# One block for all stages behind the filter, with each stage's weights and first inputs prepared in the end of the stage ahead

**Trace summary.** How to read it: one execution, slowest core, us unless ns; L and a number is a source line. 1 busy time by engine, 2 the same in 40 slices (tenths; PEclk the granted TensorE clock), 3 DMA queues, 4 the chain that set the end, 5 groups by cost and what they waited for, 6 DMA issues and landing times.

```text
span 3120.8 us, 43156 instructions
## 1 busy us (share of the span) xinstructions
PE 2795.7 (90%) x16148; PEld 2121.5 (68%) x16148; DVE 1797.0 (58%) x3401; ACT 1425.6 (46%) x2322; POOL 800.5 (26%) x615
## 2 busy tenths in 40 slices
PE   2588888886994999993999999999999999999998
PEld 1245555544773777783887878777877787777897
DVE  3588988884863666664343435353535352555665
ACT  1233333332652443433555555555555555544554
POOL 0045565564883111111010101010101010111122
PEclk9799999998996999996999999999999999999999
DMA  1111111002431111103010104241324033569441
GB/s 46 37 32 48 43 41 40 27 27 73 143 121 64 35 41 40 40 28 134 1 41 14 41 14 155 95 162 34 136 96 165 29 127 107 180 220 302 133 136 55
DMA packets 167085, 257.82 MB, mean 83 GB/s; under 512 B 12083, under 2 KB 135941, under 8 KB 157712
## 3 DMA queue, kind: packets, MB, share of 16 engines
q1 hardware_dynamic: 166928, 255.73, 24.7%
HBM read 188.59 MB, written 67.11 MB: 82 GB/s over the span
## 4 chain that ended last, share of the span: by engine, by line
PE 49%; DMA 1%; DVE 1%; ACT 1%; issue 0%; SPq 0%; POOL 0%; POOLq 0%; ACTq 0%
PE t_pg L89 7%; PE t_pg L91 7%; PE t_pg L90 7%; PE t_pH L89 4%; PE t_pH L91 4%; PE t_pH L90 4%; PE t_pH L1243 4%; PE t_pH L1245 4%; PE t_pH L1244 4%; PE t_pT L1862 2%; PE t_pT L1895 2%; DMA t_base<-base_rows_dram 1%; PE t_pT L1854 0%; PE t_pT L268 0%; PE t_pT L1879 0%
## 5 line engine op out<-in xcount | busy, mean ns | idle before, releaser
L1220 DVE TENSOR_TENSOR t_gp_lo<-t_gp_lo_whole,t_gp_hi 128x512 fp32r<-128x512 f32 x512 | 413.6, 809 | 738.8 <-ACT t_gp_hi L1215 737.1
L1210 ACT ACTIVATE t_gp_lo_whole<-t_pg,t_b 128x512 f32<-128x512 f32 x384 | 262.8, 684 | 430.4 <-PE t_pg L91 424.4
L89 PE MATMUL t_pg<-t_hp_hi,t_w_lo 128*128 128x512 f32 x1024 | 409.7, 400 | 0.0
L90 PE MATMUL t_pg<-t_hp_lo,t_w_hi 128*128 128x512 f32 x1024 | 406.1, 397 | 0.0
L91 PE MATMUL t_pg<-t_hp_hi,t_w_hi 128*128 128x512 f32 x1024 | 406.0, 396 | 0.0
L1215 ACT ACTIVATE t_gp_hi<-t_gp_lo_whole 128x512 fp32r<-128x512 f32 x512 | 324.1, 633 | 16.3
L1243 PE MATMUL t_pH<-t_w_hi,t_gp_lo 128*128 128x256 f32 x1024 | 291.7, 285 | 0.0
L1245 PE MATMUL t_pH<-t_w_hi,t_gp_hi 128*128 128x256 f32 x1024 | 288.1, 281 | 0.0
L1244 PE MATMUL t_pH<-t_w_lo,t_gp_hi 128*128 128x256 f32 x1024 | 287.7, 281 | 0.0
L89 PEld LDWEIGHTS t_pg<-t_hp_hi,t_w_lo 128*128 128x128 f32 x1024 | 193.3, 189 | 50.6 <-ACT t_gp_lo_whole L1210 8.4
L91 PEld LDWEIGHTS t_pg<-t_hp_hi,t_w_hi 128*128 128x128 f32 x1024 | 193.3, 189 | 47.6
(11 more groups left out here) (269 smaller groups left out, 5459.7 us busy)
## 6 DMA issues: line engine op xcount, KB each, us to landing
t_tw<-expert_rows_dram SPq DMA_DIRECT2D x64, 1024.0 KB, 7.3
t_xres<-x_after SPq DMA_DIRECT2D x32, 512.0 KB, 5.4
t_base<-base_rows_dram SPq DMA_DIRECT2D x64, 256.0 KB, 7.5
batch_weights<-t_mw SPq DMA_DIRECT2D x64, 256.0 KB, 2.3
t_raw<-batch_weights SPq DMA_DIRECT2D x128, 128.0 KB, 5.9
hy_x<-u_dram SPq DMA_DIRECT2D x16, 512.0 KB, 4.0
hy_x<-u_dram SPq DMA_DIRECT2D x8, 1024.0 KB, 5.8
x_after<-hy_zy SPq DMA_DIRECT2D x8, 1024.0 KB, 4.3
```

The source lines that it names most:

```text
L89: pe.matmul(out, w_lo, x_hi, start=start, stop=False)
L90: pe.matmul(out, w_hi, x_lo, start=False, stop=False)
L1210: act.activation(self.g[s], self.pg[s][:, :], ACT.Gelu_apprx_tanh, bias=bias).then_inc(self.g_done, 1)
L1220: dve.tensor_tensor(self.gp[s][1][:, :], self.g[s], self.gp[s][0][:, :].bitcast(F32), ALU.subtract).then_inc(self.lo_done, 1)
```

**Timings so far.**

| what | us |
|---|---|
| median of 3 runs | 3125.96 (3123.36 to 3129.58) |
| the profiled execution, its own time | 3122.54 |
| its span in the profile | 3120.8 |
| TensorE busy in the span | 2795.7 (90%) |
| VectorE busy | 1797.0 (58%) |
| ScalarE busy | 1425.6 (46%) |
| GpSimd busy | 800.5 (26%) |
| mean granted TensorE clock | 0.958 of full speed |

**Computes.**

```python
x = x + _layernorm(_L0_attn_ref(_layernorm(x), ...))   # long convolution by FFT: the "filter" stage (hy)
x = x + _layernorm(_L0_ffn_ref(_layernorm(x), ...))    # channel mix (cm): r * (relu(xk Wk)^2 Wv)
x = x + _layernorm(_L1_attn_ref(_layernorm(x), ...))   # linear attention (la), then three MLP levels (t)
x = x + _layernorm(_L1_ffn_ref(_layernorm(x), ...))    # gated mix of 8 experts' weights, one MLP per sequence (t)

# inside _L1_attn_ref
x = x + _linear_attn_with_memory(layernorm(x, ln1_g, ln1_b), wq, wk, wv, wo)
h = layernorm(x, ln2_g, ln2_b)
for l in range(LEVELS):
    h = gelu(h @ cms_w1[l] + cms_b1[l]) @ cms_w2[l] + cms_b2[l]
return x + h
```

**Patch.** The two later stages become generators in the same block as the first two. Every engine's stream hands over from one to the next at marked points (`yield`), so that parts of the next stage stand ahead of the last parts of the present one. `load_weights`, its barriers and the barriers and semaphore clears between the stages are gone; a few waits on the former stage's semaphores stand in their place. To fit SBUF and PSUM, the tiles lie in shared regions (`Room`), and an unsplit value now lies in the memory of its own low half (`twins`): in linear attention this holds for the weights and for `hf`, whose `take` waits on the former block's value products (`v_mm`). Only level 0's weights are split in linear attention's end; those of levels 1 and 2 are loaded behind its last store and split during the first batch's phases. Some semaphores are merged, and the last expert-mixing visits are placed at other phases.

```diff
 # linear attention
+        for n, src in (("q", wq), ("k", wk), ("v", wv), ("o", wo)):
+            sp.dma_start(flat(w_raw[n]), src).then_inc(w_loaded, 16)
...
+        front.load(sp, 0, 0)
+        front.load(sp, 0, 1)
+        yield
...
         def take(p, par):
             i = 2 * p + par
-                wait(act, hlo_done, i)
+            wait(act, v_mm, 2 * i)
...
+        act.wait_ge(w_loaded, W_COUNT)
+        for n in "qkvo":
+            act.activation(flat(w[n][0]), flat(w_raw[n]), ACT.Identity).then_inc(whi_done, 1)
+        yield
+        take(0, 0)
+        yield
...
+        for b in range(2):
+            front.stats(dve, 0, b)
+        yield
+        front.norm(dve, 0, 0)
+        for n, name in enumerate("qkvo"):
+            dve.wait_ge(whi_done, n + 1)
+            dve.tensor_tensor(flat(w[name][1]), flat(w_raw[name]), flat(w[name][0]).bitcast(F32),
+                              ALU.subtract).then_inc(wlo_done, 1)
+        yield
+        low(0, 0)
+        yield
...
+        pe.wait_ge(cm["xT_done"], NBLK)
+        turn(0, 0)
+        yield
+        pe.wait_ge(wlo_done, 4)
+        feature_major(0, 0, "q", q_mm)
...
+        yield from rounds(pe, NBLK, body)
+        yield
+        output(END - 1, 1, TT - 1)
+        project_out(END - 1, 1)
+        yield
 # levels and experts
-        load_weights(nc, "tl", ..., split)
+        def level_high(l, k):
+            act.wait_ge(l_loaded[l], 32)
+            ...
+            act.activation(hi, raw_, ACT.Identity).then_inc(lhi_done, 1)
+
+        for k in range(4):
+            if k == 2:
+                yield
+            level_high(0, k)
+        yield
+
+        act.wait_ge(la["v_mm"], 2 * NBLK)
+        act.wait_ge(small_loaded, SMALL_COUNT)
+        take(0, 0, 0)
+        high(0, 0, 0)
+        yield
...
+                    if p == 0 and f < 4 and (l, b) in ((0, 1), (1, 0)):
+                        level_high(1 if b else 2, f)
...
+        for k in range(4):
+            if k == 2:
+                yield
+            level_low(0, k)
+        yield
+        for b in range(2):
+            front.stats(dve, 0, b)
+            front.norm(dve, 0, b)
+        dve.memset(ones[:, :], 1.0).then_inc(ones_done, 1)
+        yield
+        halves(0, 0)
+        yield
...
+        pe.wait_ge(la["s_ev"], PG * TT * NBLK)
+        front_turn(0, 0)
+        yield
+        pe.wait_ge(ones_done, 1)
+        pe.wait_ge(la["m_ev"], (2 * TT - 1) * NBLK // 2)
+        front_turn(0, 1)
...
 # program: TensorE's stream (the other engines' streams are interleaved in the same way)
             def _(pe):
+                c, l, e = (s["tensor"](pe) for s in (cm, la, le))
                 hy["tensor"](pe)
-                cm["tensor"](pe)
-        linear_attention(nc, xs[1], mid, consts, ...)
-        levels_and_experts(nc, xs[1], mid, xs[2], out, hT, mw, consts, ...)
+                next(c)
+                next(l)
+                next(c)
+                next(l)
+                next(l)
+                next(l)
+                next(l)
+                next(e)
+                next(l)
+                next(e)
```

More of the change, by code:

```diff
@@ L77, in rest, with more @@
             self.step(p, 1)
-        for p, par in self.after[:len(self.after) - leave]:
-            self.step(p, par)
+        self.more(len(self.after) - leave)
+    def more(self, k):
+        for _ in range(k):
+            self.step(*self.after.pop(0))
 def skewed(eng, n, ahead, behind, body):
@@ L144, in twins @@
     def twins(self, name, shape):
[L146 removed]
+        at = self.room.at
         lo = self.sb(name, shape, F32R)
@@ new lines, in tensor, with body @@
+        feature_major(0, 0, "k", k_mm)
+        for m in range(2):
+            token_values(0, 0, m)
+        for m in range(2):
+            turn_keys(0, 0, m)
+        pe.wait_ge(cm["kr_done"], NBLK)
+        pe.wait_ge(cm["sig_done"], NBLK)
+        pe.wait_ge(cm["z_done"], NBLK)
+        def body(p, par, first, last):
+            nxt = after(p, par)
+            prv = None if first else before(p, par)
+            scores(p, par, 0)
+            if not last:
+                turn(*nxt)
+            if prv:
+                output(*prv, TT - 1)
+            add_state(p, par, 0)
+            scores(p, par, 1)
+            output(p, par, 0)
+            add_state(p, par, 1)
+            if not last:
+                feature_major(*nxt, "q", q_mm)
+            scores(p, par, 2)
+            if prv:
+                project_out(*prv)
+            output(p, par, 1)
+            add_state(p, par, 2)
+            if not last:
+                feature_major(*nxt, "k", k_mm)
+            scores(p, par, 3)
+            if not last:
+                token_values(*nxt, 0)
+                token_values(*nxt, 1)
+            output(p, par, 2)
+            add_state(p, par, 3)
+            if not last:
+                turn_keys(*nxt, 0)
+                turn_keys(*nxt, 1)
@@ L1186, in __init__ @@
             self.gp.append((ph.sb(f"gp_hi{n}", [P, BLK], F32R), lo))
-        self.pg = [ph.ps(f"pg{n}", [P, BLK]) for n in range(RING)]
+        self.pg = banks
         self.mm = ph.sem("hid_mm")
@@ new lines, in levels_and_experts, with level @@
+    ph = Phase(nc, ctx, "t", rooms["first"])
+    w1, w2, raws = [None] * LEVELS, [None] * LEVELS, [None] * LEVELS
+    w_at = [None] * LEVELS
+    def level(l):
+        w_at[l] = ph.room.at
+        lo1, raw1 = ph.twins(f"w1_lo{l}", [P, DH, HID])
+        lo2, raw2 = ph.twins(f"w2_lo{l}", [P, FT, D])
+        w1[l] = ph.sb(f"w1_hi{l}", [P, DH, HID], F32R), lo1
+        w2[l] = ph.sb(f"w2_hi{l}", [P, FT, D], F32R), lo2
+        raws[l] = raw1, raw2
+    level(0)
+    front = Front(ph, n_dram, consts["ident"], rooms=(rooms["first"], rooms["small"]))
@@ new lines, in levels_and_experts @@
+    ph.room = rooms["small"]
+    gb = ph.sb("gb", [P, 2, DH])
+    b1 = ph.sb("b1", [P, LEVELS, FT])
+    b2 = ph.sb("b2", [P, LEVELS, DH])
+    b2row = ph.sb("b2row", [P, D])
+    gw1 = ph.sb("gw1", [P, DH, D])
+    gb1 = ph.sb("gb1", [P, DH])
+    gw2 = ph.sb("gw2", [P, DH, EXPERTS])
+    gb2 = ph.sb("gb2", [EXPERTS, 1])
+    esel = ph.sb("esel", [EXPERTS, P])
+    delta = ph.sb("delta", [P, GROUP])
+    tb1 = ph.sb("tb1", [EXPERTS, HID])
+    eb1 = ph.sb("eb1", [P, FT])
+    tb2 = ph.sb("tb2", [EXPERTS, D])
@@ new lines, in levels_and_experts @@
+    mb1 = ph.sb("mb1", [P, BATCH, FT])
+    hsum = ph.sb("hsum", [P, DH, NBLK])
+    hm = ph.sb("hm", [P, DH, TEAM])
+    gT = ph.sb("gT", [EXPERTS, BATCH])
+    gP = ph.sb("gP", [P, TEAM])
+    gB = ph.sb("gB", [EXPERTS, TEAM, P])
+    ones = ph.sb("ones", [EXPERTS, P])
+    mix = [ph.sb(f"mix{b}", [P, TEAM, GROUP]) for b in range(2)]
+    gate = TokenNorm(ph, "gate")
+    back = Back(ph, rooms=(rooms["second"], rooms["small"]))
+    mw = [None, ph.sb("mw1", [P, CUT])]
+    ph.room = rooms["halves"]
@@ new lines, in levels_and_experts @@
+    hp, hf = [], []
+    for b in range(2):
+        lo, x = ph.twins(f"hp_lo{b}", [P, DH, BLK])
+        hp.append((ph.sb(f"hp_hi{b}", [P, DH, BLK], F32R), lo))
+        hf.append(x[:, :, :])
+    ph.room = rooms["third"]
+    pH = [ph.ps(f"pH{h}", [P, BLK]) for h in range(DH)]
+    pg = [ph.ps(f"pg{n}", [P, BLK]) for n in range(2)]
+    pT = [ph.ps(f"pT{h}", [P, BLK]) for h in range(DH)]
+    pg += [ph.ps(f"pg{n}", [P, BLK]) for n in range(2, RING)]
+    hid = Hidden(ph, pg)
+    level(1)
+    ph.room = rooms["second"]
@@ new lines, in levels_and_experts @@
+    level(2)
+    xres = ph.sb("xres", [P, TT, D])
+    mb2 = ph.sb("mb2", [P, BATCH, D])
+    xg = ph.sb("xg", [P, TT * D])
+    tw = [ph.sb(f"tw{b}", [P, SLICES, CUT]) for b in range(2)]
+    base = [ph.sb(f"base{b}", [P, CUT]) for b in range(2)]
+    mw[0] = ph.sb("mw0", [P, CUT])
+    raw_first, raw_next = (Room(nc, w_at[l]).sb(f"t_raw{l}", [P, 4, HID], F32) for l in (1, 2))
+    xg_tokens = xg[:, :].rearrange("p (t d) -> p t d", d=D)
+    xg_T = xg[:, :].rearrange("p (h n) -> p h n", n=BLK)
@@ new lines, in levels_and_experts @@
+    small_loaded = ph.sem("small_loaded")
+    SMALL_COUNT = 16 * len(small)
+    l_loaded = [ph.sem(f"l_loaded{l}") for l in range(LEVELS)]
+    lhi_done, llo_done = ph.sem("lhi"), ph.sem("llo")
+    res_loaded = ph.sem("res_loaded")
+    moved = ph.sem("moved")
+    hf_done = [ph.sem(f"hf{b}") for b in range(2)]
+    hhi_done = [ph.sem(f"hhi{b}") for b in range(2)]
+    hlo_done = [ph.sem(f"hlo{b}") for b in range(2)]
+    z_done = ph.sem("z")
+    ones_done = ph.sem("ones")
+    g_turned, g_taken, g_mm, g_summed, g_stored = (ph.sem(f"g_{n}") for n in ("turned", "taken", "mm", "summed",
+                                                                               "stored"))
@@ new lines, in levels_and_experts, with order @@
+    PHASES = 2 * LEVELS * BATCH
+    LAG = 3
+    ODD = {(0, 0): 3, (0, 1): 2, (1, 1): 4, (2, 0): 1, (2, 1): 3}
+    EVEN = {(0, 0): 3, (0, 1): 2, (2, 0): 1}
+    PLACES = [(p, l, b, f) for p in range(3, BATCH) for (l, b), f in (ODD if p % 2 else EVEN).items()]
```

(303 more changed lines are left out.)

1856 lines of the change are left out of this document (770 added, 1086 removed).

**Outcome.** The kernel now needs 2.5% less time.

The kernel now takes 3047.9 us (median of four runs; 3046.9 to 3049.43) against 3126.49 us before (four runs; 3123.36 to 3129.58), a ratio of 0.9749 with a 95% interval of 0.9732 to 0.9766. The profiled execution took 3049.43 us, its span 3047.6 us.

The account below looks back on a forecast made before the run. TensorE was taken as the bound on both sides of two holes. About 96 us on offer, less 7 for transposes and hand-over and 8 for VectorE's work, gave 81 us less: 3045 us, range 3028 to 3066 us.

Parts of the forecast that it names:

- the two holes on TensorE: TensorE between channel mix and linear attention, 45.2 us, and between linear attention and levels, 47.6 us: preparation can move ahead.
- The step that missed: VectorE's level 0 splits and first norms in linear attention's last two blocks: 8 us estimated to show.
- four splits of 2.29 us for level 0: VectorE work added in linear attention's last two blocks; with the first norms, 8 us estimated to show.
- the first norms: Two on VectorE, up to 3.4 us each plus statistics, in linear attention's last two blocks; within the 8 us.
- the slow first products behind the holes: TensorE's 512-column products after each hole, 0.78 to 0.79 us against 0.39: some 3 us to be saved.
- The 6 to 8 us for transposes and hand-over: On TensorE at the closed holes: transposes stay, plus another microsecond or two of hand-over waits; 6 to 8 us.
- The strongest counter-case: Linear attention's loop slows, waiting for former block's value products, 6 us in each of 16 blocks: about 3141 us; slower 0.03.

**Why the total came out right although a step missed.**

**The cause of the gain.** The main cause is that the two holes on TensorE between the stages are closed: 45.2 us to -0.35 and 47.6 us to 0.6 in the profiled runs, 92.6 us together. The prediction named these holes and their sizes, and that was right. Three quarters of that were closed by the preparation ahead of the former stage's end, and only the rest by the missing barriers and the splits that moved elsewhere: with everything in one block but each stage's work behind the former one's, holes of 34.3 and 36.0 us were still there and the kernel took 3078.16 us, where the whole change takes 3047.9 and the kernel before 3126.49. The preparation is dear, though: it closes 70 us and costs about 41 us elsewhere, so by the medians it is worth 30.3 us of the 78.6 (23.3 by the profiled spans). The other 48.3 us came with nothing prepared ahead (in the profiled runs 22.5 of shorter holes, 16.5 in the experts and 9.5 in the levels).

**The step that missed: what the preparation costs.** The prediction sized it as VectorE's splits and norms in linear attention's last two blocks, 8 us. Linear attention grew by 36.0 us, from 435.3 to 471.3, and with each stage's work behind the former one's it fell back to 433.7. Only 11.9 us of the growth lie at the end. Another 25.7 us lie at the start, where the prediction looked for no cost (between the two it is 1.6 us shorter than before):

- 9.0 us of wait on TensorE, with the slow products behind it, are ScalarE's. The channel mix's last two normalisations stand in its stream ahead of linear attention's first evictions, and each must wait for its factors from GpSimd. ScalarE in the kernel after:

```profile
951.25 2.08 ACT L328 ACTIVATE cm_z<-cm_z,cm_back_shift,cm_back_scale 128x256 f32<-128x256 f32 x4 [4.27 <-POOL cm_back_shift L323]
957.08 2.07 ACT L328 ACTIVATE cm_z<-cm_z,cm_back_shift,cm_back_scale 128x256 f32<-128x256 f32 x4 [3.76 <-POOL cm_back_shift L323]
959.06 1.24 ACT L892 ACTIVATE la_qE<-la_pA,la_parity 128x512 f32<-128x512 f32 x2
```

  TensorE's products, from 948.78 to 951.9, sit finished until 959.06. GpSimd has a part in it: the first pair of factors has its inputs at 947.42, but GpSimd comes to it at 949.93, behind eight operations that it does ahead of time for the norm of linear attention's second block. No run took this wait away alone; that it costs the first interval's 8.1 us is read from the trace.
- About 10 us came from the DMA queue. The levels' 17 loads of weights and constants stood ahead of linear attention's third token block; with that one load moved ahead of them the kernel took 3037.11 us, and linear attention 461.2 us.
- The rest, some 7 us, is by the trace level 0's split; no run moved it alone. It does not stand in linear attention's end, as the description of the change and the prediction have it, but behind the first and the second block. VectorE in the kernel after, ahead of the masking that TensorE needs, at 1005.28 and 1036.79:

```profile
1003.01 2.36 DVE L1855 TENSOR_TENSOR t_w_lo<-t_w_lo_whole,t_w_hi 128x1024 fp32r<-128x1024 f32 x2 [1.94 <-ACT t_w_hi L1697]
...
1034.51 2.36 DVE L1855 TENSOR_TENSOR t_w_lo<-t_w_lo_whole,t_w_hi 128x1024 fp32r<-128x1024 f32 x2 [1.78 <-ACT t_w_hi L1697]
```

  The prediction counted four splits of 2.29 us for level 0. There were six of that size for three levels before, so two for level 0; the four pieces that stand here take 4.7 us together.

At the end it is the first norms, as predicted in kind: 9 us of them in one piece held the score masks, and TensorE waited 6.1 us. With half of them moved behind the last block the wait was 1.6 us, but the end shortened by only 3.4 us, with a wait of 2.63 us instead of 1.98 behind the moved half.

The common form of these four is an engine or a queue that works through its stream in order: what is put ahead of a needed piece delays it even if the engine idles on the average. The Trainium skill, "PSUM — Partial Sum Buffer", section "Engine vs sequencer instructions", calls the queues of ScalarE, VectorE and GpSimd strict FIFO (first in, first out). The trace agrees: in the kernel after, VectorE's masks of 1392.82 stand behind 9 us of norms of which 2.8 us are VectorE waiting for GpSimd.

**What the prediction left out.** It gave nothing to the moved expert-mixing visits, and no reason for that. They gave 14.7 us: with the old places put back the kernel took 3062.64 us, and TensorE waited 13.2 us in eight waits on the DMA of base rows, against 1.8 us in one.

**The low clock and the transposes.** The prediction took 3 us for the slow first products behind the holes. They are gone there: the first level product takes 0.47 us and the next 0.39, where the first took 0.78 and the next six 0.63 each before. But as many slow products now stand behind the new waits in linear attention (0.79 us at 960.84), so on the whole nothing of this shows. The 6 to 8 us for transposes and hand-over are not left of the holes either: the transposes now stand ahead of the former stage's last products or right behind them (1.04 us at 943.80 and at 1419.93), and what they cost lies in the channel mix's 3.4 us and in linear attention.

**The strongest counter-case.** It was that linear attention's loop slows because a value and its low half now share memory. In the loop's middle the interval between blocks is 26.5 to 26.8 us, 26.7 to 26.9 before: it did not happen.

**The sum.** Predicted 96 - 7 - 8 = 81 us. In the profiled runs: 92.6 us of holes, less 36.0 in linear attention, 3.4 in the channel mix, 2.3 in the filter (scatter) and 1.8 at the very end, plus 14.9 in the experts and 9.2 in the levels: 73.2 us, the difference of the spans. By the medians it is 78.6 us. The forecast of 3045 us was near by luck: a cost that was under-sized by 28 us and gains of 24 us that were left out cancelled. The levels' 9.2 us are in part open. They appear in the same size with nothing prepared ahead (1225.2 us against 1234.7 before), and all five kernels with one block have 1223.7 to 1225.5, so neither the preparation nor scatter is their cause. It isn't waits either: TensorE waits 5.2 us in this stretch before and 5.4 after, and is busy 1229.5 and 1220.0 us with as many products, so each product starts a little sooner behind the one ahead. Merged semaphores and new tile places were not told apart.

**What to carry to other kernels.**

A hole between two stages is closed by moving the next stage's loads, splits and first norms ahead; here taking the barriers away, with two thirds of the levels' splits, closed only a quarter. But price every piece at the exact place where it enters each engine's stream and each DMA queue, since what it holds up is the next needed instruction, not the engine's average. Look first at the two ends of the former and the next stage: next token blocks that stand behind many weight loads, and the former stage's last evictions ahead of the next one's first. When a change of order brings in several moves, time each alone: here two that were hardly visible in the description were worth 10 and 15 us.

**What the runs showed of the hardware.**

How long TensorE waited did not by itself settle whether its clock fell. With the norms cut in two, TensorE was busy for 7.1 of 8 us at the full clock, then waited 1.59 us and ran score products that came one mask at a time; the granted clock was 0.50 of full from 1390.7 to 1397.3. With the 6.11 us wait it was 0.50 from 1391 to 1401. But some 15 us after the clock had risen, in the same run with the norms cut, a longer wait of 2.63 us left the clock at full:

```profile
1390.70:1397.30 6.60, 6.60 (x58) 4.80 (x58) 3.71 (x8) 0.38 (x1) 0.00 (x0) 0.50 0.00 0
1409.00:1412.00 3.00, 0.48 (x20) 0.21 (x8) 1.66 (x6) 1.91 (x3) 1.21 (x2) 1.00 0.00 0
1412.00:1417.00 5.00, 4.01 (x33) 3.81 (x33) 2.48 (x4) 0.00 (x0) 0.00 (x0) 1.00 0.02 3
```

And one wait of 1.98 us, ahead of the last output projection, was followed by the full clock in the kernel after (first product 0.39 us) and by a low one in the run with the third block loaded first (0.58 us, and a granted clock of 0.50 from 1403.4 to 1406.7):

```profile
1415.85 0.39 PE L95 MATMUL la_pA<-la_wo_hi,la_yp_lo 128*128 128x256 f32 x1 [1.98 <-DVE la_yp_lo L995]
```

```profile
1403.32 0.58 PE L95 MATMUL la_pA<-la_wo_hi,la_yp_lo 128*128 128x256 f32 x1 [1.98 <-DVE la_yp_lo L995]
```

So cutting most of a wait gave back the wait, and of the slow stretch behind it only a part (at least 6.6 us of low clock, against at least 10).

The Trainium skill, "TensorE: Matmul & The Clock Gate", section "Part 1: The HAM clock gate", has two levels, 1.2 and 2.4 GHz, chosen by how busy TensorE has recently been. The rows agree on the levels: 0.50 of full is the lower one.
